# The fourth group's layers stand behind all field copies, and the last group's sums get their own PSUM banks

### Which function is being tuned?

```python
embed = tables[jnp.arange(FIELD_NUM)[None, :], sparse_inputs]      # (2048, 26, 32)
p = jnp.einsum('bfe,bge->bfg', embed, embed)
l_z = jnp.einsum('bfe,feh->bh', embed, w_z)                        # h = 256
l_p = jnp.einsum('bfg,fgh->bh', p, w_p)
l_1 = jax.nn.relu(jnp.concatenate([l_z + l_p + l_b, dense_inputs], axis=-1))
h = jax.nn.relu(l_1 @ W1 + b1)                                     # 128
return jax.nn.sigmoid(h @ Wf + bf)
```

### What was edited?

ScalarE runs the three layer steps of the fourth group behind all field copies of the last group, around the laying of its rows and pairs. TensorE takes that group's two layer sums behind most of the last group's sums. For this `ps_h0` becomes two pairs of banks, used in turn, and `ps_copy` has two banks in place of four, so that each copy waits for the multiplication two units earlier. The last group (2 tiles wide) uses the tile places 2 and 3 of `field_rows` and `pair_rows`, which the fourth (places 0 and 1) leaves unused, so that it waits only for the sums of the third group (`OVER`). One more of the last group's field sums comes early on TensorE (`HELD`), and its wait for a late multiplication is gone.

```diff
-    COPIES = 4
+    COPIES = 2
+    SUMS = 2
+    PLACED = [slice(0, n) for n in ABREAST[:-1]] + [slice(ABREAST[-2], ABREAST[-2] + ABREAST[-1])]
+    OVER = [r - 1 for r in range(GROUPS - 1)] + [GROUPS - 3]
-    HELD = 3
+    HELD = 4
+    FOURTH = END - 1
-        ps_h0 = ps("ps_h0", [P, HALVES, BANK])
+        ps_h0 = ps("ps_h0", [P, SUMS, HALVES, BANK])
+        def h0_of(r):
+            return ps_h0[:, r % SUMS, :, :]
...
# sync (the same OVER and PLACED stand in all other waits and writes of field_rows and pair_rows)
-                        sp.wait_ge(lz_summed, MOVED * (r - 1) + j + 1)
+                        sp.wait_ge(lz_summed, MOVED * OVER[r] + j + 1)
...
# scalar, copy_fields
-                n = here + 1 - COPIES
-                if n >= 0 and n % 2:
+                n = here - COPIES
+                if n >= 0:
...
# scalar, program order
-                        if first == 8:
+                        if first == 8 and p < END:
                             make_hidden0(p - 1)
-                        if first == 12:
+                        if first == 12 and p < END:
                             make_hidden1(p - 1)
-                        if first == 14:
+                        if first == 14 and p < END:
                             make_scores(p - 1)
...
                 if p == END:
+                    make_hidden0(FOURTH)
                     lay_last_rows(p)
+                    make_hidden1(FOURTH)
                 for u in range(PLACES):
                     lay_pairs(p, len(PAIR_MOVES[p]) - 2, u)
...
             lay_last_pairs(END)
+            make_scores(FOURTH)
             make_hidden0(END)
             make_hidden1(END)
             make_scores(END)
...
# tensor
-                if r and j == 0:
-                    pe.wait_ge(hidden0_made, HALVES * r)
+                if r >= SUMS and j == 0:
+                    pe.wait_ge(hidden0_made, HALVES * (r + 1 - SUMS))
...
-                sum_h1(r)
-                sum_logit(r)
+                if r < FOURTH:
+                    sum_h1(r)
+                    sum_logit(r)
 
             for j in range(HELD):
                 sum_lz(END, j)
-            sum_dense(END)
             for c in range(BLOCKS - 1):
                 sum_lp(END, c)
-            pe.wait_ge(multiplied, STAGES_BEFORE[END] + stage_of(END, NF - LAST - 1) + 1)
-            for j in range(HELD, MOVED):
+            for j in range(HELD, MOVED - 1):
                 sum_lz(END, j)
-            for c in range(BLOCKS - 1, TAIL + 1):
-                sum_lp(END, c)
+            sum_h1(FOURTH)
+            sum_logit(FOURTH)
+            sum_dense(END)
+            sum_lz(END, MOVED - 1)
+            sum_lp(END, BLOCKS - 1)
+            sum_lp(END, TAIL)
             sum_h1(END)
             sum_logit(END)
```

More of the change, by code:

```diff
@@ L247, in side_by_side @@
                 return laid.rearrange("p q t b -> p (q t b)")
-            return laid[:, :, 0:ABREAST[r], :].rearrange("p q t b -> p q (t b)")
+            return laid[:, :, PLACED[r], :].rearrange("p q t b -> p q (t b)")
         def across(r, bank):
@@ L295, in _ @@
                     if r:
-                        sp.wait_ge(lz_summed, MOVED * (r - 1) + j + 1)
+                        sp.wait_ge(lz_summed, MOVED * OVER[r] + j + 1)
                     sp.wait_ge(passed[j], DMA * QUADS * (r + 1))
-                    sp.dma_start(field_rows[:, j, :, 0:n, :].rearrange("p q k b -> p q (k b)"),
+                    sp.dma_start(field_rows[:, j, :, PLACED[r], :].rearrange("p q k b -> p q (k b)"),
                                  passage[j, :, :, :, 0:n * Q].rearrange("u e q x -> (u e) q x")).then_inc(rows_in[j], DMA)
@@ L302, in _ @@
             sp.wait_ge(rows_turned, CH * (r + 1))
-            sp.wait_ge(lp_summed, (TAIL + 1) * r)
+            sp.wait_ge(lp_summed, (TAIL + 1) * (OVER[r] + 1))
             for q in range(QUADS // 2):
                 for u in range(LAST):
-                    sp.dma_start(pair_rows[Q * u:Q * (u + 1), TAIL, q, 0:ABREAST[r], :].rearrange("p k b -> p (k b)"),
+                    sp.dma_start(pair_rows[Q * u:Q * (u + 1), TAIL, q, PLACED[r], :].rearrange("p k b -> p (k b)"),
                                  rows_T[Q * q:Q * (q + 1), MOVED, u, 0:ABREAST[r], :].rearrange("p k b -> p (k b)"))\
@@ L457, in lay_tail @@
                 if r:
-                    dve.wait_ge(lp_summed, (TAIL + 1) * r)
+                    dve.wait_ge(lp_summed, (TAIL + 1) * (OVER[r] + 1))
                 for u in range(LAST):
                     for q in range(QUADS // 2):
-                        ins = nc.vector.transpose(pair_rows[LATE + Q * u:LATE + Q * (u + 1), TAIL, q, 0:k, :],
+                        ins = nc.vector.transpose(pair_rows[LATE + Q * u:LATE + Q * (u + 1), TAIL, q, PLACED[r], :],
                                                   pairs[Q * q:Q * (q + 1), 0:k, EARLY + Q * u:EARLY + Q * (u + 1)])
@@ L468, in make_hidden0_half @@
                 dve.wait_ge(h1_summed, r)
-                nc.vector.tensor_scalar(hidden0[:, 1, 0:WIDTH[r]], ps_h0[:, 1, 0:WIDTH[r]], lb_col[:, 1:2], 0.0, ALU.add, ALU.max)\
+                nc.vector.tensor_scalar(hidden0[:, 1, 0:WIDTH[r]], h0_of(r)[:, 1, 0:WIDTH[r]], lb_col[:, 1:2], 0.0, ALU.add, ALU.max)\
                     .then_inc(half_made, 1)
@@ L544, in lay_last_rows @@
                 if r:
-                    act.wait_ge(lp_summed, (TAIL + 1) * r)
+                    act.wait_ge(lp_summed, (TAIL + 1) * (OVER[r] + 1))
                 for q in range(QUADS // 2 if r == END else 0, QUADS):
                     for u in range(LAST):
-                        ins = nc.scalar.copy(pair_rows[Q * u:Q * (u + 1), TAIL, q, 0:ABREAST[r], :],
+                        ins = nc.scalar.copy(pair_rows[Q * u:Q * (u + 1), TAIL, q, PLACED[r], :],
                                              rows_T[Q * q:Q * (q + 1), MOVED, u, 0:ABREAST[r], :])
@@ L557, in lay_pairs @@
                     if r:
-                        act.wait_ge(lp_summed, (TAIL + 1) * (r - 1) + end)
+                        act.wait_ge(lp_summed, (TAIL + 1) * OVER[r] + end)
                 for q in range(QUADS):
-                    ins = nc.scalar.copy(pair_rows[Q * u:Q * (u + 1), first:end, q, 0:ABREAST[r], :],
+                    ins = nc.scalar.copy(pair_rows[Q * u:Q * (u + 1), first:end, q, PLACED[r], :],
                                          pairs_T[Q * q:Q * (q + 1), first:end, 0:ABREAST[r], u, :])
@@ L569, in lay_last_pairs @@
                     for q in range(QUADS // 2, QUADS):
-                        ins = nc.scalar.copy(pair_rows[LATE + Q * u:LATE + Q * (u + 1), TAIL, q, 0:ABREAST[r], :],
+                        ins = nc.scalar.copy(pair_rows[LATE + Q * u:LATE + Q * (u + 1), TAIL, q, PLACED[r], :],
                                              pairs_T[Q * q:Q * (q + 1), TAIL, 0:ABREAST[r], u, :])
@@ L583, in make_hidden0 @@
                 for h in range(HALVES if r < END else 1):
-                    nc.scalar.activation(hidden0[:, h, 0:WIDTH[r]], ps_h0[:, h, 0:WIDTH[r]], ACT.Relu, bias=lb_col[:, h:h + 1])\
+                    nc.scalar.activation(hidden0[:, h, 0:WIDTH[r]], h0_of(r)[:, h, 0:WIDTH[r]], ACT.Relu, bias=lb_col[:, h:h + 1])\
                         .then_inc(hidden0_made, 1)
@@ L645, in sum_lz @@
                     pe.wait_ge(wz_in, DMA * 2)
-                if r and j == 0:
-                    pe.wait_ge(hidden0_made, HALVES * r)
+                if r >= SUMS and j == 0:
+                    pe.wait_ge(hidden0_made, HALVES * (r + 1 - SUMS))
                 pe.wait_ge(rows_in[j], DMA * (r + 1))
                 for h in range(HALVES):
-                    ins = nc.tensor.matmul(across(r, ps_h0[:, h, :]), wz[:, j, h * P:(h + 1) * P],
+                    ins = nc.tensor.matmul(across(r, h0_of(r)[:, h, :]), wz[:, j, h * P:(h + 1) * P],
                                            side_by_side(r, field_rows[:, j, :, :, :]), start=(j == 0), stop=False)
@@ L665, in sum_lp @@
                 for h in range(HALVES):
-                    ins = nc.tensor.matmul(across(r, ps_h0[:, h, :]), w_pair[0:n, c, h * P:(h + 1) * P],
+                    ins = nc.tensor.matmul(across(r, h0_of(r)[:, h, :]), w_pair[0:n, c, h * P:(h + 1) * P],
                                            side_by_side(r, pair_rows[:, c, :, :, :])[0:n], start=False, stop=(c == TAIL))
```

### What does the profiler show before the change?

How to read it: one execution, slowest core, us unless ns; L and a number is a source line. 1 busy time by engine, 2 the same in 40 slices (tenths; PEclk the granted TensorE clock), 3 DMA queues, 4 the chain that set the end, 5 groups by cost and what they waited for, 6 DMA issues and landing times.

```text
span 639.1 us, 1798 instructions
## 1 busy us (share of the span) xinstructions
PE 160.1 (25%) x244; PEld 64.8 (10%) x244; DVE 422.2 (66%) x280; ACT 81.5 (13%) x221; POOL 433.5 (68%) x430
## 2 busy tenths in 40 slices
PE   0021123201512531025202530124443230001516
PEld 0000001000200110002000100001121120000303
DVE  4103798999535989997127689998669913001995
ACT  0000000003201200014001000005110310001324
POOL 6777777777777777777777777777777777760000
PEclk9999665555766855656655765566665555555657
DMA  6154353431352433222332433121322222100100
GB/s 136 25 34 46 15 50 39 47 45 13 29 62 14 47 45 45 24 33 17 39 45 16 41 45 45 14 42 12 48 40 28 29 23 33 12 3 1 33 20 17
DMA packets 44571, 21.63 MB, mean 34 GB/s; under 512 B 24448, under 2 KB 42253, under 8 KB 44557
## 3 DMA queue, kind: packets, MB, share of 16 engines
q0 software_dynamic: 13312, 6.84, 21.1%
q1 hardware_dynamic: 31246, 14.67, 8.8%
HBM read 15.14 MB, written 6.30 MB: 34 GB/s over the span
## 4 chain that ended last, share of the span: by engine, by line
POOL 57%; issue 25%; another core or an unknown queue 9%; DVE 5%; ACT 2%; DMA 1%; PE 1%; DVEq 0%; ACTq 0%
POOL rows L336 57%; DVE pairs L416 2%; DVE prod L402 2%; ACT pair_rows L560 1%; DMA rows<-in_L_rec_tables,which 1%; DMA raw<-in_r_sparse_inputs 0%; PE ps_h L694 0%; ACT pair_rows L548 0%; ACT pair_rows L570 0%; PE ps_h L666 0%; DVE rows_T L435 0%; ACT ps_copy L539 0%; ACT scores L598 0%; PE ps_end L702 0%
## 5 line engine op out<-in xcount | busy, mean ns | idle before, releaser
L336 POOL DMA_INDIRECT rows<-in_L_rec_tables,which x416 | 423.5, 1018 | 135.4 <-issue 133.2
L402 DVE TENSOR_TENSOR prod<-ps_copy,rows 128x128 f32<-128x128 f32 (+35 forms) x130 | 198.9, 1572 | 200.0 <-issue 111.6
L416 DVE TENSOR_REDUCE pairs<-prod 128x40 f32<-128x1280 f32 (+19 forms) x66 | 193.2, 2933 | 0.0
L650 PE MATMUL ps_h<-field_rows,wz 128*128 128x512 f32 (+1 forms) x120 | 80.6, 831 | 239.0 <-DMA field_rows<-passage 225.1
L666 PE MATMUL ps_h<-pair_rows,w_pair 96*128 96x512 f32 (+5 forms) x80 | 49.1, 779 | 91.1 <-issue 73.3
L539 ACT COPY ps_copy<-rows 128x256 f32<-128x256 f32 (+3 forms) x60 | 20.5, 350 | 361.8 <-DMA rows<-in_L_rec_tables,which 211.3
L650 PEld LDWEIGHTS ps_h<-field_rows,wz 128*128 128x128 f32 x120 | 33.7, 303 | 285.8 <-DMA field_rows<-passage 214.6
L694 PE MATMUL ps_h<-hidden,w 128*128 128x512 f32 (+1 forms) x20 | 15.1, 913 | 116.4 <-ACT hidden L584 60.7
L560 ACT COPY pair_rows<-pairs_T 32x384 f32<-32x384 f32 (+2 forms) x84 | 31.2, 372 | 65.6 <-issue 39.6
L666 PEld LDWEIGHTS ps_h<-pair_rows,w_pair 96*128 96x128 f32 (+2 forms) x80 | 21.9, 290 | 118.4 <-issue 96.8
L435 DVE STREAM_TRANSPOSE rows_T<-rows 128x512 f32<-128x512 f32 (+2 forms) x35 | 19.7, 562 | 0.0
(11 more groups left out here) (24 smaller groups left out, 22.9 us busy)
## 6 DMA issues: line engine op xcount, KB each, us to landing
rows<-in_L_rec_tables,which POOLq DMA_INDIRECT x416
passage<-rows_T SPq DMA_DIRECT2D x72, 64.0 KB
field_rows<-passage SPq DMA_DIRECT2D x18, 256.0 KB
passage<-rows_T SPq DMA_DIRECT2D x48, 32.0 KB
field_rows<-passage SPq DMA_DIRECT2D x12, 128.0 KB
wz<-in_L_rec_w_z SPq DMA_DIRECT2D x1, 768.0 KB
w_pair<-in_w_low SPq DMA_DIRECT2D x1, 288.0 KB
w_back<-in_w_high SPq DMA_DIRECT2D x1, 288.0 KB
```

What stands on the lines that cost most here:

```text
L336: nc.gpsimd.indirect_dma_start(rows_of(p)[:, f, k, :], None, table_rows, bass.IndirectOffsetOnAxis(ap=which[:, t, f:f + 1], axis=0),).then ...
L402: ins = nc.vector.tensor_tensor(products(p, s)[:, :, at:at + high - low, :], own.broadcast_to([P, tiles, high - low, E]), rows_of(p)[:, lo ...
L416: nc.vector.tensor_reduce(pairs[:, 0:tiles_of(p), first:end], products(p, s), AX.X, ALU.add).then_inc(summed, 1)
L650: ins = nc.tensor.matmul(across(r, ps_h0[:, h, :]), wz[:, j, h * P:(h + 1) * P], side_by_side(r, field_rows[:, j, :, :, :]), start=(j == 0 ...
```

### How fast was the old version?

| | before |
|---|---|
| time, median of 3 runs | 641.86 us (640.14 to 642.12) |
| profiled execution, its own time | 640.92 us |
| its span | 639.1 us |
| GpSimd (POOL) busy | 433.5 us, 68% |
| VectorE (DVE) busy | 422.2 us, 66% |
| TensorE (PE) busy | 160.1 us, 25% |
| ScalarE (ACT) busy | 81.5 us, 13% |
| of this, POOL / DVE / ACT busy in 532 to 560 us | 21.34 / 0.09 / 0.00 us |
| POOL / DVE / ACT busy in 560 to 588 us | 9.67 / 0.00 / 0.80 us |
| POOL / DVE / ACT busy in 588 to 632 us | 0.00 / 43.48 / 14.86 us |

### Did it help?

The kernel now needs 5.7% less time.

The changed kernel takes 604.7 us (median of 8 runs, 602.28 to 605.77) against 640.57 us (8 runs) of the kernel before: a ratio of 0.9428, with a 95% interval of 0.9406 to 0.9449. That is 36 us less. The profiled execution took 602.5 us, its span is 600.7 us.

What follows compares the result with a forecast made beforehand. GpSimd's gather was taken to bound most of the kernel, something else where the change acts. VectorE's end near 574.5 us plus tail 7, layers 4 and banks 2 gave near 588; release at 587 gave 601; forecast 600 us, range 585 to 643.

Steps and rivals of the forecast that it cites:

- Case two: ScalarE released at 587 us again, then last pairs' copies (3 us), fourth group's layers (4 us) and tail (7 us): 601 us.
- case one: Nothing stands: VectorE goes on near 532 us, ends its 42 us near 574.5 us; with tail and layers, near 588 us.
- 14 us were allowed: Work behind ScalarE's release at 587 us: last pairs' copies 3 us, fourth group's layers 4 us, tail 7 us.
- so the condition held near 527 us: ScalarE's wait at L580 for the fourth group's pair sums counted as met near 527 us, though ScalarE stood 60.5 us.
- the case of 646 us: Standing belongs to ScalarE's place in its stream; 60 us stay, banks and tail add 4 us; slower by over 0.3%: 0.16.
- VectorE [...] through its 42 us near 574.5 us: VectorE's last 42 us of work, begun at 588.2 us before, could go on near 532 us and end near 574.5 us.
- Allowed: 2 us: Cost allowed for two copy banks in place of four, since ScalarE's order of work, not the banks, holds the copies.

### Why was the prediction nearly right, and where it was not?

- **The main cause of the gain is ScalarE's order.** In the kernel before, ScalarE waited for TensorE's signal that the fourth group's pair sums are done, from 526.6 to 587.1 us, with the last group's field copies behind that wait, and VectorE idled 56.1 us for them. The change puts the copies first. With only the first layer step put back in its old place, the changed kernel took 640.1 us and VectorE idled 56.9 us again. With only ScalarE's order changed, the kernel before took 610.9 us, 30 of the 36 us. The forecast put its gain on this order, and this step held.
- **The other 6 us are TensorE's.** Separate banks and places let it take most of the last group's sums before the fourth group's layers. With the old single pair it ran the last group's field and pair sums between 592.3 and 604 us, at the very end. The forecast had no term for this.
- **Case two held, not case one, and the 600 us have some luck in them.** The forecast had 588 us if nothing stands and 601 us if ScalarE is released at 587 us again, and named 600 us, between the two. The release came at 587.4 us. But the forecast gave no reason why it should stay there, and it held the wait to be met at 527 us. Its sums also end at the start of the store, which in the kernel before stood at 637.35 us in an execution of 640.92 us, so 3.6 us were left out: case two should have read near 604.6 us. In the changed kernel the store began at 598.94 us, 11.5 us behind the release where 14 us were allowed, in an execution of 602.5 us; the median is 604.7 us.
- **The step that failed: "so the condition held near 527 us".** The forecast took ScalarE's wait for the fourth group's pair sums as met at 527 us, by the record of the last pair sum (524.98 us, 2.07 us long). But the signals of those four sums arrived at 557.7, 568.2, 578.7 and 587.1 us. ScalarE's 60.5 us were a true wait for TensorE's signals and no riddle of ScalarE's own. The wide range and the case of 646 us (the standing belongs to ScalarE's place in its stream) came from this error: with 20 TensorE instructions left out and ScalarE's stream unchanged, the standing ended at 563.6 us.
- **What made TensorE late.** While GpSimd's gathers run, TensorE's instructions are signalled at a pace of one in about 1.4 us. Between the logit's signal of the third group at 474.2 us and the release at 587.1 us lie 84 of its instructions (48 for the field sums, 4 for the dense part, 32 for the pair sums): 113 us, 1.34 us each. With 20 of them left out the last field sum was signalled 26.6 us sooner, the release came at 563.6 us and the kernel took 623.6 us; with fewer signals but the same instructions it stayed at 587.7 us and the time at 640.6 us. A group of two tiles needs as many instructions as one of four, 96 with its two layers, which at 1.34 us each is 129 us by estimate. The gathers of the third group, of four tiles, took 144 us from first to last, those of the fourth and the last, of two tiles, 73 and 71 us. So TensorE's signals could keep up with four tiles and not with two. No run varied the size of a group, so this last step is argued and not shown.
- **What set 587 us.** The pace ends some 27 us behind the last gather, and then what is held back comes at once. Without the last 36 gathers the four signals came together at 536.3 us and the kernel took 591.4 us. Both kernels issue their last gather near 560 us, so both release at 587 us. That is one run without the gathers beside the kernels with them. In the kernel before, the count of instructions alone would have ended close by: 84 of them from 474.2 us at 1.40 us each is 592 us, by estimate.
- **"VectorE [...] through its 42 us near 574.5 us" was 13 us too early.** ScalarE is held to the same pace. In the changed kernel its small copies of 0.24 us mostly start 1.40 us apart, from 544 to 585 us, and the field copies stand among them. VectorE waited 3.66, 3.26 and 6.21 us for such copies, 13.1 us together, and got the last one at 585.26 us. In the end this hid behind the release at 587.4 us.
- **The two copy banks.** Allowed: 2 us. Measured alone, in ScalarE's old order: 640.49 against 640.46 us, nothing.

The Trainium skill, in "Perfetto Trace Analysis" under "Tensor Engine Instruction (MATMUL, LD_WEIGHTS)", says that the end of a matmul in a profile is computed from its size, and that the semaphore is updated only later, once PSUM has acknowledged the writes. The trace agrees that the two are different things, and here they are 60 us apart (527.1 and 587.1 us).

Why an instruction costs 1.4 us while gathers run is open. The gaps between the starts of ScalarE's small copies come in steps of 0.7 us: 1.40 us mostly, and 0.72 or 2.1 us at times. This would fit two of something, at 0.7 us each, for an instruction, but nothing here shows it. VectorE was not held to that pace: in the changed kernel it started 14 instructions from 528.45 to 538.65 us, 0.78 us apart. It isn't the loading of code either: in the kernel before no packet of an instruction queue moved from 474 to 561 us. The Trainium skill, in "NOTIFIC — the notification-queue block" under "7.1 Overflow: three behaviours, one of which stalls the engine", says that the unit that writes trace records holds its producers up rather than lose a record inside it, and that could be such a thing. Every execution here was recorded, the timed ones too, so no run can say whether the recording itself is the cause.

### What carries over to other kernels?

When an engine waits and the profile names no releaser, look for the time at which the signal it waits for arrived, and don't take the recorded end of the instruction for it. On an engine that copies for the busiest one, put waits for a lagging engine behind the copies: here that gave 30 of 36 us without removing any work. Where every instruction costs the same however small it is, count instructions and not busy time: TensorE was 25% busy, and yet its signal came 60 us behind the recorded end.

### What did the runs show of the hardware?

- During GpSimd's stream of indirect gathers TensorE's instructions were signalled 1.34 to 1.4 us apart and ScalarE's small copies started mostly 1.40 us apart, though the copies themselves take 0.24 us. Behind 14 us without an instruction a burst came first: 12 larger copies of ScalarE back to back in 4.32 us at 505.49 us in the changed kernel, 0.36 us each, and from 511 us slow ones. VectorE started instructions 0.78 us apart in the same stream.
- This outlasts the gathers: it ended 27 to 28 us behind the start of the last one, both when that was near 560 us and when it was at 509 us. It doesn't need DMA traffic: in the kernel before no packet moved between 570 and 587 us.
- What had been held back then came within a fraction of a microsecond: four signals of TensorE in 0.2 us in the kernel without the last gathers.
